# A graph layer on one core: the linear map ahead of the sums, twelve counted chunks a step at offsets read by ScalarE, and no early chunks

### What is the reference?

```python
def _L0_gnn_ref(feat, W, b, src, dst):
    N = feat.shape[0]                                   # 12500 nodes, 128 features
    degs = segment_sum(ones(dst.shape), dst, N)         # 200000 edges, dst sorted
    norm = maximum(degs, 1.0) ** (-0.5)
    edge_in = concatenate([feat[dst], feat[src]], axis=-1)
    msg = edge_in @ W.T + b                             # W: 128 x 256
    msg = (norm[src] * norm[dst])[:, None] * msg
    return segment_sum(msg, dst, N)

h = maximum(layernorm(x), 0.0)
out = x + _L0_gnn_ref(h, W, b, src, dst)
```

### Which lines change?

W is applied to all tiles in the first stage. GpSimd makes max(x - mean, 0), TensorE turns it and multiplies it with both halves of W at once, and ScalarE brings both results back: the half for the source goes, scaled by VectorE, into the table; the half for the node itself goes to HBM (`own_rows`) and is read again at the end. A finished tile then needs three VectorE operations and no matmul. Early chunks and their path are gone, and one plain turn (N1) stands ahead of the steps. A step has 24 gathered and 12 counted chunks; a chunk's 14 columns go to a column number that GpSimd computes from the edges and ScalarE reads into a register for each chunk. The accumulator of the counted product (DENSE) and its low one-hots (OHL) have two buffers. By the constants this makes 43 steps instead of 41, 1047 gathered chunks instead of 1098 (and 96 early ones), 516 counted instead of 369, and 43 x 98 = 4214 matmuls with the table instead of 4018.

```diff
-    EC = 96
-    EGC = 8
-    EG = EC // EGC
     GR = 12
-    GP = 9
+    GP = 12
     W14 = 14
     NR = 2
-    N1 = 9
+    N1 = 1
...
+        own_rows = nc.dram_tensor("own_rows", (TILES * P, D), f32, kind="Internal").ap()
...
+    BUILDS = ... ((0, 1, 2, 3, 4, 5, 6), (7, 8, 9, 10, 11))[i]
     def build_slots(r):
-        if r == N1 - 1:
-            return (0, 1, 3, 4, 5, 7, 8, 9, 11)
-        return BUILD_SLOTS[:len(BUILDS[r])]
+        return {12: range(12), 7: (0, 1, 3, 5, 7, 8, 10), 5: (0, 2, 3, 5, 7), 0: ()}[len(BUILDS[r])]
...
 # GpSimd, first stage
-            pool.wait_ge(early_ready, 1)
-            for c in range(EC):
...
-                pool.indirect_dma_start(ER[:, c, 0:D], None, x[:, :],
-                                        bass.IndirectOffsetOnAxis(ap=early_idx[:, c:c + 1], axis=0)).then_inc(early_landed, 16)
+            def unscaled_rows(i):
+                for u in range(FIRST_UNIT[i], FIRST_UNIT[i + 1]):
+                    t, n = UNITS[u]
+                    for k in range(t, t + n):
+                        last = U.tensor_scalar(xall[:, k, :], xall[:, k, :], mean[:, k:k + 1], 0.0, ALU.subtract, ALU.max)
+                    last.then_inc(rows_ready, 1)
...
+            for q in range(GP):
+                link(U.tensor_tensor(offs[:, :, q + 1:q + 2], offs[:, :, q:q + 1], span[:, :, q:q + 1], ALU.add))
+            link(U.tensor_tensor(offs, offs, nodes[:, 0:GP + 1].unsqueeze(1).broadcast_to([P, S, GP + 1]), ALU.add))
+            U.tensor_copy(off_i[0:1, :].rearrange("p (s k) -> p s k", k=GP), offs[0:1, :, 0:GP])
...
 # TensorE, first stage
+            def turn_rows(u):
...
+                for k in range(n):
+                    last = T.transpose(TURNED[u % 2][:, k * D:(k + 1) * D], xall[:, t + k, :], ident[:, :])
+                last.then_inc(rows_turned, 1)
+            def transform(u):
...
+                        last = T.matmul(YZ[k % 3][:, 2 * i * D:2 * (i + 1) * D], rT[u % 2][:, at_:at_ + D], wT[:, :],
+                                        start=True, stop=True)
...
 # ScalarE, first stage
+            def turned_rows(u):
...
+                A_.copy(rT[u % 2][:, 0:n * D], TURNED[u % 2][:, 0:n * D]).then_inc(turned_out, 1)
+            def transformed_rows(u):
...
+                    A_.copy(both[:, t:t + n, :, :], YZ[k % 3][:, 0:2 * n * D].rearrange("p (t k d) -> p t k d", k=2, d=D)).then_inc(
+                        transformed_out, 1)
...
 # ScalarE, steps
                 def move_counts(m):
                     s, q = ALL_BUILDS[m]
...
+                    column = act.value_load(off_i[0:1, GP * s + q:GP * s + q + 1], min_val=0, max_val=LAST_OFF)
                     for i, (h0, h1) in enumerate(PARTS):
                         act.wait_ge(built, 3 * m + i + 1)
-                        A_.copy(A[s % 2][:, h0:h1, W14 * q:W14 * (q + 1)],
+                        if q:
+                            act.wait_ge(counts_moved, 3 * (m - 1) + i + 1)
+                        A_.copy(A[s % 2][:, h0:h1, bass.ds(column, W14)],
                                 BUILD[i][:, 0:(h1 - h0) * W14].rearrange("p (h w) -> p h w", w=W14)).then_inc(counts_moved, 1)
...
 # TensorE, steps
                 def dense(s, h0, h1):
                     if h0 == 0:
                         pe.wait_ge(counts_moved, 3 * GP * (s + 1))
-                        pe.wait_ge(a_clear, 2)
-                        if s:
-                            pe.wait_ge(p_summed, s)
...
+                        if s >= 2:
+                            pe.wait_ge(p_summed, s - 1)
                     for h in range(h0, h1):
-                        last = T.matmul(DENSE[:, 0:3 * (D + 1)], A[s % 2][:, h, :], H3[:, h, 0:3 * (D + 1)],
+                        last = T.matmul(DENSE[s % 2][:, 0:3 * (D + 1)], A[s % 2][:, h, :], H3[:, h, 0:3 * (D + 1)],
...
-                        for n, t in enumerate(fins):
-                            if FIN_SLOTS[n][0] == j:
-                                turn_tile(t, ORDER_OF[t])
-                            if FIN_SLOTS[n][1] == j:
-                                finish_tile(t, ORDER_OF[t])
 # VectorE, steps
+                def finish(v):
+                    tiles = DONE[v]
+                    for t in tiles:
...
+                        last = V.scalar_tensor_tensor(out=z_st[t % 3][0:r, :], in0=z_st[t % 3][0:r, :], scalar=rstd[0:r, t:t + 1],
+                                                      in1=bB[0:r, :], op0=ALU.mult, op1=ALU.add)
...
+                        link(V.scalar_tensor_tensor(out=t1[0:r, :], in0=z_st[t % 3][0:r, :], scalar=acc_slot(t)[0:r, D:D + 1],
+                                                    in1=acc_slot(t)[0:r, 0:D], op0=ALU.mult, op1=ALU.add))
...
+                        last = V.scalar_tensor_tensor(out=o_st[t % 3][0:r, :], in0=t1[0:r, :], scalar=norm[0:r, t:t + 1],
+                                                      in1=x_st[t % 3][0:r, :], op0=ALU.mult, op1=ALU.add)
```

More of the change, by code:

```diff
@@ L45, in gnn_layer @@
     HOT_PASSES = [(0, 2), (2, 4), (4, 6), (6, 7)]
+    PAIRS = len(HOT_PASSES)
+    PAIR_TILES = [(CUTS[p0], CUTS[p1]) for p0, p1 in HOT_PASSES]
     HPC = 2 * PC
@@ L50, in gnn_layer @@
     assert E % P == P // 2 and PAD % DB == 0
-    EC = 96
-    EGC = 8
-    EG = EC // EGC
+    UNITS, FIRST_UNIT = [], []
+    for i in range(PASSES):
+        FIRST_UNIT.append(len(UNITS))
+        UNITS += [(t, min(4, CUTS[i + 1] - t)) for t in range(CUTS[i], CUTS[i + 1], 4)]
+    FIRST_UNIT.append(len(UNITS))
+    NU = len(UNITS)
+    PASS_OF = [i for i in range(PASSES) for _ in range(FIRST_UNIT[i], FIRST_UNIT[i + 1])]
+    HALVES = [(u, t + k, min(2, n - k)) for u, (t, n) in enumerate(UNITS) for k in range(0, n, 2)]
+    HALVES_TO = [sum(1 for h in HALVES if h[0] < u) for u in range(NU + 1)]
+    SPLIT_FROM = 6
+    SPLITS_TO = [min(max(0, u - 1), max(0, (u - SPLIT_FROM) * 13 // 10)) for u in range(NU + 1)]
+    SPLITS = [list(range(SPLITS_TO[u], SPLITS_TO[u + 1])) for u in range(NU)]
+    SPLITS.append(list(range(SPLITS_TO[NU], NU + 2)))
+    CUT_AT = {2: 0, 8: 1, 11: 2, 14: 3}
+    HOT_AT = {3: 1, 9: 2, 12: 3}
+    COUNT_END = {1: 0, 7: 1, 10: 2, 13: 3}
+    TURN_END = {3: 0, 9: 1, 12: 2, 15: 3}
+    DEG_AT = {4: 0, 10: 1, 13: 2, 16: 3}
+    NORM_AT = {5: 0, 11: 1, 14: 2, 17: 3}
+    STATS_AT = {0: 1, 1: 2, 4: 3, 6: 4, 7: 5, 8: 6}
+    BASE_AT, CHECK_REL_AT, CHECK_AT, SUM_AT, FLAG_END = 0, 7, 14, 20, 22
     GR = 12
-    GP = 9
+    GP = 12
     W14 = 14
     NR = 2
-    N1 = 9
+    N1 = 1
     SLOTS = 16
     HI = TILES
-    HB3 = 33
     PARTS = [(0, 33), (33, 66), (66, 98)]
@@ L71, in gnn_layer @@
     TAIL = [(c, min(GR, REAL_CH - c)) for c in range(CT, REAL_CH, GR)]
-    RG = [(C1 + GR * r, GR) for r in range(N1)]
+    RG = [(GR * r, GR) for r in range(N1)]
     RG += [(CS + K * s + GR * i, GR) for s in range(S) for i in range(NR)]
@@ L76, in gnn_layer @@
     R0 = [sum(k for _, k in RG[:r]) for r in range(len(RG) + 1)]
[L77 to L81, removed]
+    TURNS = len(RG) + 1
+    CLEAR = 100
+    LAST_OFF = P - W14
+    FIRST_OFF = CLEAR - W14
     def place_of_turn(r):
@@ L110, in gnn_layer @@
         at = nxt
[L111 to L139, removed]
     def builds_of(r):
@@ L147, in builds_of @@
             return []
-        per = -(-GP // NR)
-        return [(s + 1, q) for q in range(i * per, min(GP, (i + 1) * per))]
+        return [(s + 1, q) for q in ((0, 1, 2, 3, 4, 5, 6), (7, 8, 9, 10, 11))[i]]
     BUILDS = [builds_of(r) for r in range(TURNS)]
@@ L204, in gnn_layer @@
         hot_a = HB[:, o0:o0 + DA * HPC // 2].bitcast(bf16).rearrange("p (m v c) -> p m v c", m=HPC // CB, c=CB)
[L205 to L223, removed]
+        o0 = 5 * STEP_E
+        stats = HB[:, o0:o0 + 6 * TILES].rearrange("p (t k) -> p t k", k=6)
+        w_in = HB[:, o0 + 6 * TILES:o0 + 6 * TILES + 2 * D]
+        assert o0 + 6 * TILES + 2 * D <= hot0
+        DIGITS_TILE = 4 * STEP_E // (H3ROW // 2)
+        STATS_TILE = 5 * STEP_E // (H3ROW // 2)
+        HOT_TILE = hot0 // (H3ROW // 2)
+        o0 = XW - 2 * CH - S * GP - 2 * S * (GP + 1)
+        LISTS_TILE = o0 // D
+        base, rel = (EX[:, o0 + i * CH:o0 + (i + 1) * CH] for i in range(2))
+        o0 += 2 * CH
+        span = EX[:, o0:o0 + S * GP].rearrange("p (s k) -> p s k", k=GP)
+        o0 += S * GP
+        offs, gaps = (EX[:, o0 + i * S * (GP + 1):o0 + (i + 1) * S * (GP + 1)].rearrange("p (s k) -> p s k", k=GP + 1)
+                      for i in range(2))
+        first_i, beyond = rel.bitcast(i32), rel[:, 0:S * GP].rearrange("p (s k) -> p s k", k=GP)
+        passed = rel[:, 0:S * (GP + 1)].rearrange("p (s k) -> p s k", k=GP + 1)
         AW = HI * P // 2
         A = [EX[:, i * AW:(i + 1) * AW].bitcast(bf16).rearrange("p (h c) -> p h c", c=P) for i in range(2)]
-        assert 2 * AW <= EW
         carve = [0]
@@ L260, in gnn_layer @@
         RB = sb("RB", [P, len(EV)], f32)
-        RBE = sb("RBE", [P, EG], f32)
+        off_i = sb("off_i", [P, S * GP], i32)
```

(284 more changed lines are left out.)

868 lines of the change are left out of this document (280 added, 588 removed).

### What did one profiled run look like?

The page is one execution under the profiler, slowest core; times in us unless marked ns, Lnnn a source line. Parts: engine busy times, 40 slices in busy tenths (PEclk is TensorE's granted clock), DMA queues, the critical chain, the costliest instruction groups (busy, mean ns, idle before and its releaser), DMA issues. The chain is left out here.

```text
span 1628.7 us, 24282 instructions
## 1 busy us (share of the span) xinstructions
PE 1379.4 (85%) x8715; PEld 891.3 (55%) x8715; DVE 941.2 (58%) x2330; ACT 704.5 (43%) x1512; POOL 1156.2 (71%) x1204
## 2 busy tenths in 40 slices
PE   3540566579999999999999999999999999999997
PEld 3440455455556556655555556556655555556654
DVE  6884888765555554554555555554554555555553
ACT  6376122234444444444444444444444444444440
POOL 7773755557777777777777777777777777777773
PEclk9955677779999999999999999999999999999998
DMA  9148333323333333333333333333333333333332
GB/s 237 47 118 206 104 96 100 104 69 84 89 91 87 88 89 90 86 91 89 86 90 84 87 90 90 85 89 90 86 91 88 86 90 83 89 89 90 85 91 58
DMA packets 111670, 154.08 MB, mean 95 GB/s; under 512 B 22750, under 2 KB 90714, under 8 KB 111356
## 3 DMA queue, kind: packets, MB, share of 16 engines
q0 software_dynamic: 55776, 115.43, 27.9%
q1 hardware_dynamic: 54046, 30.79, 7.3%
q10 hardware_dynamic: 1728, 6.29, 1.2%
HBM read 136.29 MB, written 16.13 MB: 94 GB/s over the span
## 5 line engine op out<-in xcount | busy, mean ns | idle before, releaser
L606 POOL DMA_INDIRECT XB<-table,srci x1098 | 1052.8, 959 | 404.9 <-issue 313.0
L1556 PE MATMUL bank<-HB,EX 128*128 128x387 bf16 x4018 | 809.4, 327 | 33.1 <-ACT EX L768 33.1
L768 ACT CAST EX<-bank 128x462 bf16<-128x462 f32 x1107 | 526.6, 550 | 546.9 <-PE bank L1544 546.9
L1556 PEld LDWEIGHTS bank<-HB,EX 128*128 128x128 bf16 x4018 | 384.0, 97 | 291.0 <-ACT EX L768 48.9
L1530 PE MATMUL bank<-XB 128*128 128x387 bf16 x1098 | 350.4, 333 | 32.6 <-issue 29.8
L1173 DVE TENSOR_SCALAR XB<-XB,rel 128x1372 bf16<-128x1372 f16 x369 | 218.4, 592 | 154.3 <-PE bank L1544 146.8
L1544 PE MATMUL bank<-XB 128*128 128x462 bf16 x1107 | 278.0, 358 | 19.2 <-DVE XB L1165 16.6
L1217 DVE SCALAR_TENSOR_TENSOR XB<-bank,XB 128x128 f32<-128x128 f32 x98 | 34.3, 350 | 245.2 <-PE bank L1579 181.4
L1530 PEld LDWEIGHTS bank<-XB 128*128 128x128 bf16 x1098 | 108.6, 99 | 118.4 <-issue 45.4
L1544 PEld LDWEIGHTS bank<-XB 128*128 128x128 bf16 x1107 | 104.6, 97 | 118.7 <-DVE XB L1165 34.3
L1158 DVE TENSOR_TENSOR XB<-bank,rel 128x1536 bf16<-128x1536 f32 x92 | 160.1, 1740 | 0.0
(11 more groups left out here) (178 smaller groups left out, 952.9 us busy)
## 6 DMA issues: line engine op xcount, KB each, us to landing
XB<-table,srci POOLq DMA_INDIRECT x1098, 2.7
table<-HB SPq DMA_DIRECT2D x5, 1358.0 KB, 12.7
XB<-in_x SPq DMA_DIRECT2D x97, 64.0 KB
out_nodes<-XB SPq DMA_DIRECT2D x97, 64.0 KB
wide_b<-in_src ACTq DMA_DIRECT2D x12, 512.0 KB, 3.9
XB<-in_x SPq DMA_DIRECT2D x6, 896.0 KB, 12.0
EX<-in_x,early_idx POOLq DMA_INDIRECT x96
table<-HB SPq DMA_DIRECT2D x1, 1455.0 KB, 10.0
```

Source lines behind the costliest of these rows:

```text
L606: pool.indirect_dma_start(G[:, n % SLOTS, :], None, table3[:, :], bass.IndirectOffsetOnAxis(ap=srci[:, c0 + j:c0 + j + 1], axis=0)).then_i ...
L768: A_.copy(A[s % 2][:, h0:h1, W14 * q:W14 * (q + 1)], BUILD[i][:, 0:(h1 - h0) * W14].rearrange("p (h w) -> p h w", w=W14)).then_inc(counts_ ...
L1556: last = T.matmul(DENSE[:, 0:3 * (D + 1)], A[s % 2][:, h, :], H3[:, h, 0:3 * (D + 1)], start=(h == 0), stop=(h == HI - 1), skip_group_chec ...
```

### How long did it take before?

| | before |
|---|---|
| median of 3 runs, us | 1631.22 (1627.73 to 1636.45) |
| profiled execution, us | 1630.77 |
| its span, us | 1628.7 |
| busy, share of the span | PE 85%, PEld 55%, DVE 58%, ACT 43%, POOL 71% |
| granted TensorE clock in 40 slices (tenths) | 9955677779999999999999999999999999999998 |
| busy PE in 40 slices (tenths) | 3540566579999999999999999999999999999997 |

### What was expected?

The prediction took GpSimd's gathers as the bound: a first stage to 225 us, then 1047 x 1.25 = 1309 us of gathers and some 18 us of drain (1327 us), sum 1552 us, range 1512 to 1605.

### What happened to the run time?

The edit saved 3.2% of the run time.

The changed kernel takes 1580.28 us (median of 4 runs, 1577.60 to 1582.21) against 1633.84 us: a ratio of 0.9676, 95% interval 0.9641 to 0.9711, 3.2% faster. The profiled execution took 1581.23 us, its span is 1579.4 us.

The account below looks back on a forecast made before the run.

Parts of the forecast that it names:

- GpSimd paces the steps, TensorE comes close behind: Steps after the first stage: GpSimd's gathers set about 30 us a step, now for 36 chunks; TensorE stays near 29 us.
- A gather costs 1.25 us, before and after: Gathers after the first stage: 1047 gathered chunks at 1.25 us each, 1309 us in all.
- The first stage ends at about 225 us: First stage, grown by transposes, float32 products, row work and stores: estimated end 225 us, between 190 and 270.
- The drain is 18 us: End of the kernel, after the gathers: some 18 us of drain, added to their 1309 us.
- ScalarE's reads of the column numbers are cheap: ScalarE in a step: 12 reads at most 0.36 us each, together with 36 copies 24 us.
- The rival, a first stage of 310 us: First stage stretched to 310 us by its four-engine chain, making 1637 us; no chance of its own, slower overall 0.08.

### Why was the forecast right about the cause and low by 28 us?

The main cause of the 3.2%: after the first stage GpSimd's indirect DMAs set the time, and twelve counted chunks a step instead of nine leave 1047 of them. The change with nine counted chunks and all else as changed took 1674.4 us, 2.7% more than the kernel before; the twelve bring 94 us. The rest of the change, taken together, is no gain by itself. With nine counted chunks the gathers began 29 us later than in the kernel before, there were 42 more of them (52 us), and what they took beyond the time of a gather alone ("stretch") grew by 28 us; against this stood 56 us less of waits between gathers, most of them in the nine early turns, and 9 us at the end. In the steps TensorE was then busy 277 of 300 us, before 285, and a step took 30.9 us, before 30.7: work taken off TensorE did not shorten it. What the linear map ahead of the sums costs or brings alone was not tried.

Point by point, the forecast of 1552 us against 1580.28:

- *GpSimd paces the steps, TensorE comes close behind.* Right. With ten of 98 matmuls of each counted product left out the kernel took 1574.1 us, where a TensorE limit would have given about 1510. With two of 24 gathers less a step it took 1547.5 us, and then TensorE's pace of 30.6 us a step took over, against 31.3 us in the changed kernel. The distance was smaller than TensorE's busy share let me think.
- *A gather costs 1.25 us, before and after.* This step failed. 1.25 us is the price of a gather alone; in the changed kernel the mean gather grew from 0.958 to 1.002 us in the steps, 58 us of stretch in all, where the kernel before had 12. With VectorE's high one-hots left out (the 0.59 us compare ahead of each counted chunk's build) a gather took 0.946 us, no stretch was left, and the kernel took 1529.6 us. The forecast had no term for what VectorE's operations do to GpSimd's gathers.
- *The first stage ends at about 225 us.* Too long by 26 us: the first gather began at 199.0 us. By luck this error hid nearly half of the one above: 58 us of stretch and 5 us of waits, less 26 us here, 7 us at the drain and 2 us of rounding in the 1.25, are the 28 us. GpSimd's row work was 89 us of the stage, 0.93 us for a tile, and I had no row for that price.
- *The drain is 18 us.* It was 11, and 20 in the kernel before. With two gathers less a step it was 17, and a tile was finished in the same way, so what sets it is not shown.
- *ScalarE's reads of the column numbers are cheap.* Nothing here speaks against it. ScalarE is busy 174 of 300 us, and TensorE's weight loads for builds waited 6.7 us for it between 700 and 1000 us. The read was not measured by itself.
- *The rival, a first stage of 310 us,* did not come: it was 199 us.

Why do the high one-hots stretch more gathers than before? Not by their number alone: with nine a step, as before, the changed kernel still had 40 us of stretch over 1140 gathers, the kernel before 12 us over 1098. What a gather pays depends on when the operation starts. Here are the gathers between 400 and 1480 us whose first 0.95 us had just one such operation beside them:

| the operation began | before: gathers, mean us | changed: gathers, mean us |
|---|---|---|
| 0.45 to 0.10 us ahead of the gather | 27, 1.10 | 122, 1.15 |
| 0.30 to 0.50 us into it | 36, 1.03 | 62, 1.08 |
| at any other time | 381, 0.95 | 217, 0.95 |

The price of a bad start is about the same in both kernels, but 14% of these gathers met one before and 46% in the changed kernel. What sets this phase was not tried; it stays open.

The Trainium skill, page "SBUF — State Buffer", section "Who interferes with whom", states that VectorE and GpSimd share a pair of SBUF ports, that a VectorE instruction in a two-port mode takes it for its whole length, and that the one that comes first keeps it. The trace agrees where the operation came first: the gather that began at 746.11 us, 0.14 us into one, took 1.26 us. Where the gather came first it agrees only in part, and there the measurement decides: the gather at 743.60 us took 0.95 us with an operation that began 0.14 us into it, the one at 740.62 us took 1.14 us with one that began 0.46 us into it. No row shows the mode itself; the one-hots' 1372 elements in 0.59 us are more than two a nanosecond. By this rule the dearer gather could have been foreseen as a risk.

### What carries over to other kernels?

Ask which engine's instruction count the time follows, and test it by taking work from each candidate: here TensorE was busy 95% of the steps and was not the limit, while GpSimd, busy 77% by the profile, never stopped, since 0.30 us of issue stand between its DMAs. When GpSimd's indirect DMAs are the limit, cost their number times the price that they have beside VectorE's operations, not the price alone, and look in the timeline for gathers longer than the shortest ones. Work taken off an engine that was not the limit brought nothing by itself here. It was meant to make room for three more counted chunks a step, which relieve the engine that was the limit; whether they would have fitted without it was not tried.

### What did the runs show of the hardware?

An indirect DMA of 128 rows took 0.948 us on GpSimd, with 0.30 us to the next. Beside one VectorE compare from float16 to bfloat16 in SBUF it took up to 1.3 us, beside two up to 1.4 us, and 0.95 us where the compare began at the other times of the table above. The delay goes the other way too: in the changed kernel between 400 and 1480 us, compares that began 0.50 to 0.65 us into a DMA took 0.69 us on average, those that began in its first 0.25 us 0.57 us.

VectorE's operations with two inputs in SBUF delay these DMAs as well. In the kernel before, one of 1.59 us had begun ahead of a DMA that then took 2.16 us:

```profile
167.88 1.59 DVE L1150 TENSOR_TENSOR XB<-XB,nodes 128x1372 f16<-128x1372 f32 x1
168.12 2.16 POOL L606 DMA_INDIRECT XB<-table,srci  x1 [0.30 <-issue]
```

Without the high one-hots, 17 of the 1047 DMAs took 0.99 to 1.10 us (and the very first 1.22 us), each of the 17 beside a three-operand operation with two inputs in SBUF, of 0.27 or 0.35 us. Over all 1047 the mean was still 0.947 us.

On GpSimd a subtract and maximum of 128 x 128 float32 took 0.69 us while VectorE ran nothing (9.71 us for 14) and 1.33 us at worst, beside a VectorE that was busy 13.5 of 18.6 us (18.60 us for another 14); over all 98 it was 0.93 us on average. Which of VectorE's operations cost the difference was not separated.
